# Five experts' Silu made from Tanh, gate rows loaded one after the other, a norm moved to ScalarE

### What is the reference?

```python
x = layernorm(x + sparse_attention(x, Wq, bq, Wk, bk, Wv, bv, Wo, bo, Wks, bks))
# mixture of experts on the tokens xt
scores = softmax(xt @ gate_w.T)
top_scores, sel = top_k(scores, 2)
for e in range(8):                       # only tokens that selected e
    xe = where(selected_e, xt * top_score, 0)
    out += (silu(xe @ w1[e]) * (xe @ w3[e])) @ w2[e]
out += (silu(xt @ w1s) * (xt @ w3s)) @ w2s
x = layernorm(x + out)
```

### Which lines change?

In steps n = 0 to 4 ScalarE takes Tanh of half its input instead of Silu. Silu(g) is g/2 (1 + tanh(g/2)), so VectorE multiplies (tanh + 1) by the gated product and then half of that by the second up-product; GpSimd's gate product is taken from the gated product into a buffer of its own (twice) and no longer waits for ScalarE. Each gate row's DMA waits for the row before it to land, not for the gating products. The loads of wo and of the experts' weights are issued one attention turn later. The second norm of unit 0 is taken by ScalarE after the Silu of step 15, from a shift that GpSimd computes, and no longer by VectorE. GpSimd compares unit 0's gates one turn earlier and splits unit 0's x one turn later. Declarations of semaphores are left out of the diff.

```diff
@@ -210,6 +210,7 @@
 
 
         gated = sb("gated", [P, 2, UTOK])
+        twice = sb("twice", [P, 2, UTOK])
         halves_of_x = q_hl[:].rearrange("p s k v q -> p s (k v q)").rearrange("p s (w t) -> p s w t", w=2)
         x_hi, x_lo = halves_of_x[:, :, 0, :], halves_of_x[:, :, 1, :]
         spent = qbd_bf[:].rearrange("p s k h q -> p (s k h q)").bitcast(F32).rearrange("p (w b t) -> p w b t", w=2, t=UTOK)
@@ -284,11 +287,12 @@
 
         W_PIECE = NE // 3
         W_PIECES = [(w, slice(e, e + W_PIECE)) for w in range(2) for e in range(0, NE, W_PIECE)]
-        W_IN_AT, W_HI_AT, W_LO_AT = 4, 7, 8
+        W_IN_AT, W_HI_AT, W_LO_AT = 5, 7, 8
         w_piece_in = [sem(f"w_piece_in{j}") for j in range(len(W_PIECES))]
         w2_in = sem("w2_in")
 
         SCALED_BY_DVE = (N_UP - 1,)
+        BY_TANH = 5
 
         WARM = (8, 1, 3, 4, 3, 1)
 
@@ -387,6 +391,7 @@
                 sp.dma_start(xn_sb[:, s], x[s].rearrange("(t p) c -> p t c", p=P)).then_inc(xn_in, 16)
             sp.wait_ge(max_ready, HALVES * 3)
             sp.dma_start(bo_sb[:], bo.to_broadcast([P, C])).then_inc(bo_in, 16)
+            sp.wait_ge(max_ready, HALVES * 4)
             sp.dma_start(wo_sb[:], wo_t).then_inc(wo_in, 16)
             for j, (w, of) in enumerate(W_PIECES):
                 sp.wait_ge(max_ready, HALVES * (W_IN_AT + j))
@@ -407,11 +412,15 @@
                 if u == 0:
                     sp.wait_ge(w_lo_ready, len(W_PIECES))
                 for e in range(EXPERTS):
-                    wait(sp, gated_ready, EXPERTS * u + e - 1 if e > 1 else 0)
+                    if e >= 1:
+                        sp.wait_ge(gate_in[u][e - 1], 16)
                     sp.dma_start(gate_b[u][:, e, :], gate_dram[u, e].partition_broadcast(P)).then_inc(gate_in[u][e], 16)
 
             for part, (u, tiles) in enumerate([(0, [0, 1]), (0, [2, 3]), (1, [0, 1]), (1, [2])]):
-                sp.wait_ge(y_ready, part + 1)
+                if u == 0:
+                    sp.wait_ge(y0_ready, tiles[-1] + 1)
+                else:
+                    sp.wait_ge(y_ready, part - 1)
                 store(sp, u, tiles)
             sp.wait_ge(y_out, 16 * 5)
 
@@ -470,6 +479,9 @@
                 pool.tensor_tensor(var[:, sets], mv[:, sets, :, 1], eps[:], ALU.add).then_inc(added, 1)
                 if sets == 0:
                     pool.tensor_scalar(less_mean[:], mv[:, 0, :, 0], -1.0, None, ALU.mult).then_inc(less_ready, 1)
+                elif u == 0:
+                    pool.wait_ge(x1_ready, UNITS)
+                    pool.tensor_scalar(less_mean[:], mv[:, 1, :, 0], -1.0, None, ALU.mult).then_inc(less2_ready, 1)
                 pool.wait_ge(added, u + 1)
                 pool.tensor_tensor(rstd[:, sets], var[:, sets], minus_half[:], ALU.pow).then_inc(ready, 1)
 
@@ -488,6 +500,11 @@
 
             def scale(n):
 
+                if n < BY_TANH:
+                    pool.wait_ge(gated_ready, routed(n))
+                    wait(pool, hid_ready, n - 1)
+                    pool.tensor_tensor(twice[:, n % 2, :], gated[:, n % 2, :], gate_of(n), ALU.mult).then_inc(scaled_ready, 1)
+                    return
                 pool.wait_ge(silu_done, n + 1)
                 pool.tensor_tensor(silu_g[:, n % 2, :], silu_g[:, n % 2, :], gate_of(n), ALU.mult).then_inc(scaled_ready, 1)
 
@@ -509,10 +526,10 @@
                 if i == 11:
                     inverse_deviation(0, 0, mv_ready, UT, var_done, rstd_ready)
                     shift1(0)
-                if i == 14:
-                    gates_compare(0)
                 if i < TURNS:
                     max_less_mask(i)
+                if i == 13:
+                    gates_compare(0)
                 if i in (4, 5):
                     pool.wait_ge(bo_in, 16)
                     pool.wait_ge(xn_in, 16 * SEQS)
@@ -522,7 +539,7 @@
                     w, of = W_PIECES[i - W_LO_AT]
                     pool.wait_ge(w_hi_ready, i - W_LO_AT + 1)
                     pool.tensor_tensor(w_lo[:, w, of, :], w_in[:, w, of, :], w_hi[:, w, of, :], ALU.subtract).then_inc(w_lo_ready, 1)
-                if i == 14:
+                if i == 15:
                     lower_x(0)
             for n in range(N_UP):
                 if n == 2:
@@ -530,6 +547,9 @@
                     shift1(1)
                 if n == NE + 5:
                     inverse_deviation(0, 1, mv2_ready, 1, var2_done, rstd2_ready)
+                    pool.wait_ge(rstd2_ready, 1)
+                    pool.wait_ge(less2_ready, 1)
+                    pool.tensor_tensor(shift[:], less_mean[:], rstd[:, 1], ALU.mult).then_inc(shift20_ready, 1)
                 if n % NE and n not in SCALED_BY_DVE:
                     scale(n)
             for h, of in enumerate([slice(0, UT // 2), slice(UT // 2, UT)]):
@@ -732,6 +752,8 @@
                     pe.wait_ge(exp_done, HALVES * (TURNS - 1) + w + 1)
                 elif w == 0:
                     wait(pe, silu_done, n - 1)
+                    if n == 2:
+                        pe.wait_ge(twice_ready, 1)
                 else:
                     wait(pe, hid_ready, n - 1)
                 if n % NE == 0 and w == 0:
@@ -930,7 +952,11 @@
                 else:
                     act.wait_ge(g_done, n + 1)
                 wait(act, hid_ready, n - 1)
-                act.activation(silu_g[:, n % 2], gated[:, n % 2] if n % NE else banks_of(n)[0][:], ACT.Silu).then_inc(silu_done, 1)
+                of = gated[:, n % 2] if n % NE else banks_of(n)[0][:]
+                if n < BY_TANH:
+                    act.activation(silu_g[:, n % 2], of, ACT.Tanh, scale=0.5).then_inc(silu_done, 1)
+                else:
+                    act.activation(silu_g[:, n % 2], of, ACT.Silu).then_inc(silu_done, 1)
 
             rough_queries(0)
             keys(0, 1)
@@ -975,6 +1001,12 @@
                     upper_x(1)
                 if n == 6:
                     copy_gates(1)
+                if n == NE + 6:
+                    act.wait_ge(shift20_ready, 1)
+                    act.wait_ge(z2_ready, 1)
+                    for t in range(UT):
+                        act.activation(y_sb[:, 0, t, :], z2[:, 0, t, :], ACT.Identity, bias=shift[:, t:t + 1],
+                                       scale=rstd[:, 1, t:t + 1]).then_inc(y0_ready, 1)
             act.wait_ge(z2_ready, UNITS + 1)
             act.wait_ge(shift2_ready, 1)
             act.activation(y_sb[:, 1, UT - 1, :], z2[:, 1, UT - 1, :], ACT.Identity, bias=shift[:, UT - 1:UT],
@@ -1113,7 +1145,7 @@
 
             def shift2(t):
                 dve.wait_ge(rstd2_ready, UNITS + 1)
-                dve.wait_ge(x1_ready, UNITS)
+                dve.wait_ge(y0_ready, UT)
                 dve.scalar_tensor_tensor(shift[:, t:t + 1], mv[:, 1, t:t + 1, 0], -1.0, rstd[:, 1, t:t + 1], ALU.mult,
                                          ALU.mult).then_inc(shift2_ready, 1)
 
@@ -1178,6 +1210,15 @@
                     dve.wait_ge(scaled_ready, routed(n))
                 else:
                     dve.wait_ge(silu_done, n + 1)
+                if n < BY_TANH:
+                    dve.wait_ge(silu_done, n + 1)
+                    dve.scalar_tensor_tensor(silu_g[:, n % 2], silu_g[:, n % 2], 1.0,
+                                             twice[:, n % 2, :] if n % NE else banks_of(n)[0][:], ALU.add, ALU.mult).then_inc(twice_ready, 1)
+                    dve.wait_ge(twice_ready, n + 1)
+                    dve.wait_ge(u_done, n + 1)
+                    dve.scalar_tensor_tensor(hid[:, n % 2, :], silu_g[:, n % 2], 0.5, banks_of(n)[1][:], ALU.mult,
+                                             ALU.mult).then_inc(hid_ready, 1)
+                    return
                 dve.wait_ge(u_done, n + 1)
                 dve.tensor_tensor(hid[:, n % 2, :], silu_g[:, n % 2], banks_of(n)[1][:], ALU.mult).then_inc(hid_ready, 1)
 
@@ -1263,9 +1304,6 @@
                     stats2(0)
                 if n == NE + 3:
                     moments2(0)
-                if n in (NE + 5, NE + 6):
-                    first = UT // 2 * (n - NE - 5)
-                    norm2(0, range(first, first + UT // 2), 1)
             norm2_moments(1)
             norm2(1, range(UT // 2), UNITS)
             shift2(UT - 1)
```

More of the change, by code:

```diff
@@ L265, in post_ln_layer @@
         shift2_ready, y_act_ready = sem("shift2_ready"), sem("y_act_ready")
+        less2_ready, shift20_ready, y0_ready = sem("less2_ready"), sem("shift20_ready"), sem("y0_ready")
         gate_step, lsub_ready, gate_ready = sem("gate_step"), sem("lsub_ready"), sem("gate_ready")
@@ L275, in post_ln_layer @@
         var2_done, rstd2_ready = sem("var2_done"), sem("rstd2_ready")
+        twice_ready = sem("twice_ready")
         gated_ready, scaled_ready = sem("gated_ready"), sem("scaled_ready")
```

### What does the profiler show before the change?

One profiled execution on the slowest core, in us unless ns is written; L12 is line 12 of the kernel. 1 busy time (PEld: TensorE's weight loads), 2 busy tenths in 40 slices (PEclk: granted clock), 3 DMA queues, 4 the chain that ended last, 5 costly groups with the idle time before them and its releaser, 6 DMA issues. The chain is left out here.

```text
span 136.7 us, 4809 instructions; the slowest of 8 cores (133.3 to 136.7 us)
## 1 busy us (share of the span) xinstructions
PE 121.1 (89%) x1971; PEld 89.4 (65%) x1972; DVE 101.7 (74%) x257; ACT 59.1 (43%) x130; POOL 87.4 (64%) x110
## 2 busy tenths in 40 slices
PE   6879989769999999998897899999999998999620
PEld 2434646546777677666786577869977886988420
DVE  6689988975999779985859824955748474869871
ACT  3463545344446554669522435166915131131101
POOL 8958598479795699896996700385365343785131
PEclk9999999999999999999999689999999999999996
DMA  4703636842211223211000032055552614335102
GB/s 108 211 8 59 131 72 151 98 87 62 63 21 46 62 62 67 64 23 42 5 5 5 3 98 62 23 89 122 86 104 44 158 44 109 113 124 111 43 0 77
DMA packets 12889, 9.79 MB, mean 72 GB/s; under 512 B 6578, under 2 KB 10420, under 8 KB 12868
## 3 DMA queue, kind: packets, MB, share of 16 engines
q1 hardware_dynamic: 12292, 9.22, 29.9%
q10 hardware_dynamic: 576, 0.26, 0.7%
HBM read 7.77 MB, written 0.56 MB: 61 GB/s over the span
## 5 line engine op out<-in xcount | busy, mean ns | idle before, releaser
L492 POOL TENSOR_TENSOR qbd_bf<-qbd_bf,gate_b 128x512 f32<-128x512 f32 x15 | 19.6, 1304 | 25.5 <-ACT qbd_bf L933 25.5
L452 POOL TENSOR_TENSOR maxmask<-rowmax,mask 128x512 bf16<-128x512 f32 x28 | 28.5, 1039 | 11.0 <-issue 6.2
L890 ACT ACTIVATE probs<-bank_b 128x512 f32<-128x512 f32 x32 | 17.5, 595 | 14.2 <-PE bank_b L544 14.2
L1047 DVE TENSOR_REDUCE rowmax<-bank_a 128x4 f32<-128x512 f32 x32 | 20.5, 681 | 0.9 <-PE bank_a L544 0.5
L933 ACT ACTIVATE qbd_bf<-gated 128x512 f32<-128x512 f32 x16 | 10.1, 631 | 23.2 <-DVE gated L1170 23.1
L544 PEld LDWEIGHTS bank_kv<-w_sb,qbd_bf 128*128 128x128 f32 x108 | 14.1, 191 | 5.5 <-DVE qbd_bf L1182 4.8
L544 PE MATMUL bank_b<-qbd_hl,kt_hi 32*128 32x256 f32 x128 | 16.4, 332 | 1.5 <-issue 1.1
L544 PE MATMUL bank_kv<-w_sb,qbd_bf 128*128 128x128 f32 x108 | 15.8, 282 | 1.9 <-DVE qbd_bf L1182 1.7
L544 PEld LDWEIGHTS bank_b<-qbd_hl,kt_hi 32*128 32x128 f32 x128 | 9.8, 187 | 6.4 <-issue 3.4
L1053 DVE RECIPROCAL rden<-bank_o 128x64 f32<-128x64 f32 x16 | 8.8, 551 | 4.5 <-PE bank_o L544 4.5
L544 PE MATMUL bank_b<-q_hl,w_hi 128*128 128x512 f32 x36 | 12.0, 415 | 0.0
(11 more groups left out here) (152 smaller groups left out, 287.2 us busy)
## 6 DMA issues: line engine op xcount, KB each, us to landing
gate_b<-gate_dram SPq DMA_DIRECT2D x16, 256.0 KB, 4.3
gate_b<-in_w SPq DMA_DIRECT2D x6, 192.0 KB, 3.1
qbd_hl<-q_hl SPq DMA_DIRECT2D x8, 112.0 KB, 2.3
w_sb<-in_w SPq DMA_DIRECT2D x3, 192.0 KB, 2.7
xt_sb<-in_x_t SPq DMA_DIRECT2D x2, 256.0 KB, 4.3
xn_sb<-in_x SPq DMA_DIRECT2D x2, 256.0 KB, 4.6
table<-in_consts SPq DMA_DIRECT2D x1, 386.0 KB, 5.3
out_y<-xn_sb SPq DMA_DIRECT2D x3, 128.0 KB, 1.8
```

The costliest lines, as they stand in the source:

```text
L452: pool.tensor_tensor(maxmask[:, i % 2, g], rowmax[:, i % 2, g].unsqueeze(2).to_broadcast([P, PAIRS, P]), mask_of(s, k).unsqueeze(1).to_bro ...
L492: pool.tensor_tensor(silu_g[:, n % 2, :], silu_g[:, n % 2, :], gate_of(n), ALU.mult).then_inc(scaled_ready, 1)
L890: act.activation(probs[:, i % 2, PER_BANK * g:PER_BANK * (g + 1)].rearrange("p h q -> p (h q)"), bank_b[g][:], ACT.Exp, scale=SCALE).then_ ...
L1047: dve.tensor_reduce(rowmax[:, i % 2, g], bank_a[g][:].rearrange("p (a j) -> p a j", a=PAIRS), AX_X, ALU.max).then_inc(max_ready, 1)
```

### What were the times without the change?

| | before |
|---|---|
| device time, median of 3 runs | 137.5 us (137.42 to 137.85) |
| the profiled execution's own time | 138.45 us |
| span of its slowest core (core 4) | 136.7 us |
| spans of all cores | 133.3 to 136.7 us |
| TensorE busy | 121.1 us, 89% |
| VectorE busy | 101.7 us, 74% |
| GpSimd busy | 87.4 us, 64% |
| ScalarE busy | 59.1 us, 43% |
| TensorE busy from 86 to 126 us | 39.3 of 40 us |
| granted TensorE clock, 76 to 86 us | 0.83 |
| granted TensorE clock, 86 to 126 us | 1.00 |

### What was predicted before the run?

The prediction took the gate rows' pace as the bound: unit 1's eighth row landing near 127.8 us loses 1.0 us, against 0.5 us gained at the stage's start, so 137.5 + 0.5 = 138.0 us, range 135.5 to 140.0.

### Did it help?

Change in run time: +6.1%.

The changed kernel took 146.17 us (median of 4 runs, 145.87 to 147.35) beside 137.68 us for the kernel before on the same chip: a ratio of 1.061 (95% interval 1.052 to 1.071). It is slower by about 8.5 us. The profiled execution took 146.41 us.

The account below looks back on a forecast made before the run.

Parts of the forecast that it names:

- the pace of the rows: Expert stage: gate rows issued one at a time, at least 3.1 us each, against about 2.2 us a row before.
- term for unit 1's eight rows: Unit 1, expert stage: eight gate rows in turn take at least about 25 us, landing near 127.8 us.
- the tail behind the last gating product: End of kernel: the chain from the last gating product to the end is the same in both kernels.
- opposite case: Gate rows: a lone row lands in 2.7 us, eight take 21.6, time about 135.7 us; faster had chance 0.36.
- the last gating product of the kernel before: Unit 1, kernel before: the last row releases the last gating product at 126.78 us.
- an earlier start of the stage: Start of expert stage: the earlier comparison of gates may bring unit 0's rows about 0.5 us forward.
- The step that failed: Unit 1's start: gates ready perhaps 1.8 us earlier, at about 102.8 us; unit 0's rows last until about 104.
- the forecast's own start: Unit 0's gate rows: begun at 79.2 us before, perhaps about 0.5 us earlier after the change.
- The gain expected of the table load and the earlier comparison: Around the gates: two 1.28 us table loads become one, gates compared earlier; unit 1's gates perhaps 1.8 us earlier.

### Why was the prediction wrong in size?

**The main cause.** The forecast was 138.0 us, from 135.5 to 140.0, against 137.5 us before; measured were 146.17. The changed kernel is 6.1% slower because each gate row is issued only when the one before it has landed. A lone row takes 3.0 us or more, and TensorE, where it does not have to wait, needs a row every 2.28 us. Put back alone, the old pacing of the rows brought the ratio from 1.061 to 0.990; put alone into the kernel before, rows one by one made it 1.047 (1.038 to 1.055). With two rows in flight, each waiting for the landing of the row two before, it was 0.986. Unit 1's rows carry most of it: with only them one by one the ratio was 1.053, with only unit 0's about 1.01.

**What was right.** The prediction took the pace of the rows as what decides. Its term for unit 1's eight rows, about 25 us, was good: on the slowest core they took 25.8 us. That is partly luck: it is eight times 3.1 us, the shortest landing of the kernel before with up to two rows in flight, and lone rows of unit 1 turned out to take 3.2 us in the mean. It took the tail behind the last gating product as unchanged, and it is 9.9 us in both. Its opposite case, a lone row in 2.7 us, did not come: the shortest landing in the slowest core's trace is 3.0 us.

**Two slips that matter little.** The prediction read the last gating product of the kernel before, at 126.78 us, as released by unit 1's last row. On all eight cores of that kernel the last row lands 0.3 to 1.9 us ahead of that product, and on the slowest VectorE is at normalisations until then. And its sum took off 0.5 us for an earlier start of the stage, though the rows' end had already been put at 127.8 us from a start set earlier; without that the same terms give 138.5 us.

**The step that failed** is where those rows start. The prediction said that unit 1's gates are ready perhaps 1.8 us earlier, so that the first row goes out at 102.8 us and the eighth lands at 127.8. It let unit 0's rows last until about 104 us, but did not let unit 1's gates wait for them. On the slowest core the first row went out at 108.88 and the last gating product ran at 134.71. Of the 6.9 us between 127.8 and 134.7, 6.1 are the start and 0.8 the rows. Three things were missed in the start; the first two add up to the 6.1:

- Unit 0's rows were given 3.1 us each, the shortest of sixteen landings. On the slowest core its first six took 25.2 us (77.05 to 102.23), 4.2 each, and on the other seven 19.5 to 22.9 us. Six at 3.1 from the same moment would have ended at 95.7, and from the forecast's own start, some 78.7, at 97.3: 4.9 us of the 6.1. Rows in a chain add up their mean, and the late ones count in full; the minimum is the wrong figure.
- Unit 1's gates are made by VectorE and TensorE between the steps of unit 0, so they wait for unit 0's rows: in the chain, the sixth row's landing at 102.23 leads by the gating product of that step to the last of the gate arithmetic, the down-product and the transposed gates. On all eight cores unit 1's first row goes out 6.5 to 7.2 us after that landing. On the slowest it took 6.65 us, where 102.8 - 97.3 leaves 5.5; 0.8 of the difference is the write of the rows to DRAM, 2.27 us on this core against 1.45 before.
- The gain expected of the table load and the earlier comparison was smaller than put. With all rows paced as before, the changed kernel issues unit 1's first row at a median of 103.7 us against 104.3 before, 0.6 us earlier and not 1.8.

The late start weighs most on the slowest core; over the eight cores it is the smaller part of the loss. In the medians of the eight cores the first row goes out 1.6 us later than before (105.9 against 104.3) and the last gating product runs 6.5 us later (131.7 against 125.2): 1.6 are the start, 4.9 the rows. With only unit 1's rows one by one, the first row went out at a median of 103.7 us, earlier than before, and the ratio was still 1.053. On the slowest core of that kernel the last product ran at 132.2 us, 4.4 past the forecast, of which 2.5 are the start (105.3) and 1.9 the rows (26.9 us). So the start is the largest error of the sum in both kernels, and the rows' own time is a second one.

**The metric makes it worse.** The device time is that of the slowest core. Before, a slow row was largely hidden: core 0's rows of unit 0 took 4.9 us in the mean and core 7's 3.3, 12 us in all over the eight, and their last gating products are 1.6 us apart. In a chain each row's time goes straight to the end. In the changed kernel's profiled execution the cores' last gating products lie from 128.7 to 134.7 us, before from 123.4 to 126.8: a spread of 6.0 us instead of 3.3. It comes with unit 0's rows: with only those one by one the spread is 5.3 us, with only unit 1's 3.4. The forecast of 127.8 is near the best core's 128.7, but the time is set by the worst.

**What the other parts are worth.** With the rows paced as before they make the kernel 1.0% faster (0.990, 0.981 to 0.998); with the rows one by one none of it shows: 1.061 with the other parts, 1.047 without them. The table loads saved are seen in the trace, one where there were three. The Trainium skill ("ScalarE: Activation LUTs", "Table sets: the hidden batching unit") puts Exp and Tanh in one set; the trace agrees, with no load between the attention's Exp, the Tanh steps and the gates' Exp. How the 1.0% divides among Tanh, the moved norm and the reordered loads was not tried apart.

The Trainium skill ("DMA: Bandwidth & Descriptors", "Rules for kernel authors") says: "Issue the DMA early, do compute, wait on its semaphore late — the fixed setup cost overlaps". That rule is of compute beside a transfer; here it is a second transfer that runs beside the first. Of a lone row's 3.1 us about 1.1 move nothing, and eight rows took 25.8 us one by one and 21.1 with two in flight. The same page of the Trainium skill ("Anatomy of one DMA — SWDGE (gpsimd) path") gives a fixed part of about 2.0 us plus bytes over 436 GB/s, which would make an estimate of 2.6 us for 256 KB; that is for DMAs issued from GpSimd, and the rows here, issued from SyncE, took 3.0 us at least, so the measurement decides.

### What carries over to other kernels?

A chain of transfers that each wait for the last one to land costs the sum of their full times from issue to landing, head and tail included; compare its mean, on the slowest core, with the pace at which the consumer needs them. Here 3.0 us or more against 2.28 us lost 6%, and a second transfer in flight gave all of it back, although on the slowest core most single ones then took longer. What is computed while such a chain runs (here the second unit's gates) also starts its own chain later.

### What was not expected of the hardware?

Rows of the same size, one at a time, took from 3.0 to 5.0 us on one core, and the slow ones kept the DMA engines busy without moving more. On core 7, unit 0's first row in the changed kernel (windows of 1 us; the last two columns are DMA share and GB/s):

```profile
79.00:80.00 1.00, 1.00 (x6) 0.83 (x5) 0.27 (x2) 0.60 (x1) 0.00 (x0) 1.00 0.60 70
80.00:81.00 1.00, 1.00 (x32) 0.61 (x34) 0.91 (x2) 0.00 (x0) 0.00 (x0) 1.00 0.79 92
```

On the same core of the kernel before, with two rows in flight:

```profile
79.00:80.00 1.00, 1.00 (x12) 0.86 (x5) 0.78 (x2) 1.00 (x1) 0.00 (x0) 1.00 0.80 248
```

At a share of 0.79 to 0.80 the engines moved 92 GB/s in one and 248 in the other. The first rows of unit 0 are slow on several cores (4.87 and 5.01 us on core 7, 4.80 and 4.83 on core 6, 3.86 and 3.97 on core 0). What slowed those packets is open; nothing was run to tell whether it is the other cores' traffic.
